# Splitting the load of source indices and opening two last sums from VectorE in a graph network kernel

### What is the reference?

```python
# layer 0
neighbor = segment_sum(edge_weight[:, None] * x[src], dst)
out = x @ W1.T + b1 + (neighbor + neighbor * x) @ W2.T + b2
out = leaky_relu(out, 0.2) / norm(out)
x1 = layernorm(x + out)
# layer 1
e = relu(attr @ ee_w1 + ee_b1) @ ee_w2 + ee_b2
h = (1 + eps) * x1 + segment_sum(x1[src] + e, dst)
h = relu(ln(h @ w1 + b1, g1, be1))      # 256 -> 1024
h = relu(ln(h @ w2 + b2, g2, be2))      # 1024 -> 1024
y = h @ w3 + b3                         # 1024 -> 256
result = layernorm(x1 + relu(ln(x1 + y, bn_g, bn_b)))
```

### What does the change do?

The load of src_all is split: columns 0 to 16 first, with a semaphore of their own that the first gathers wait for, and the other 408 columns behind the first attribute load. GpSimd waits for those after the first 17 gathers. For the last two blocks VectorE writes x1 + bias into the bank before the third layer's products (base_y), in place of ScalarE's fill with the bias (open_y) and VectorE's later add; the last block's sum is in ps_s in place of ps_y. Statistics and the first scaling read the bank directly (finish1_based). The last split of activations moves ahead of the second statistics of the block before.

```diff
-            sp.dma_start(src_all[:, :], src).then_inc(src_in, 16)
+            sp.dma_start(src_all[:, 0:TILES], src[:, 0:TILES]).then_inc(first_src_in, 16)
             ... dst, weight, we1 loads
             load_attr(0, 0)
+            sp.dma_start(src_all[:, TILES:BLOCKS * TILES], src[:, TILES:BLOCKS * TILES]).then_inc(src_in, 16)
 GpSimd
-            pool.wait_ge(src_in, 16)
+            pool.wait_ge(first_src_in, 16)
             ... 17 gathers
+            pool.wait_ge(src_in, 16)
 TensorE, layer3
-                        pe.wait_ge(y_open, b + 1)
+                        if isinstance(b, int) and b == LAST - 1:
+                            pe.wait_ge(y_based, 1)
+                        else:
+                            pe.wait_ge(y_open, b + 1)
 TensorE, last_blocks
-                    pe.wait_ge(y_open, BLOCKS)
+                    pe.wait_ge(y_based, 2)
...
-                            mm = three(ps_y[:, 0:D], [a2[:, a, k, :] for a in range(2)],
+                            mm = three(ps_s[:, 0:D], [a2[:, a, k, :] for a in range(2)],
 ScalarE, last_blocks
                     h_high(LAST)
-                    open_y(LAST - 1)
...
                     normalize(1, LAST, (1, LAST - 1))
-                    open_y(LAST)
                     last_relu()
 VectorE
+                def base_y(b):
+                    if b == LAST - 1:
+                        dve.wait_ge(bias_in[2], 16)
+                        dve.wait_ge(x1_in, 16 * LAST)
+                        bank = ps_y
+                    else:
+                        dve.wait_ge(x1_last_in, 16)
+                        bank = ps_s
+                    dve.tensor_tensor(bank[:, 0:D], x1_of(b)[:, :], bias_12[:, H:H + D], ALU.add).then_inc(y_based, 1)
+
+                def finish1_based(b):
+                    bank = ps_s if b == LAST else ps_y
+                    dve.wait_ge(y_done, b + 1)
+                    dve.bn_stats(fs[:, :], bank[:, 0:D]).then_inc(fin, 2)
+                    aggregate(fm[:, 0:2], fs[:, :], fin, FIN * b + 2)
+                    dve.wait_ge(fin, FIN * b + 3)
+                    dve.scalar_tensor_tensor(t[:, :], bank[:, 0:D], fm[:, 0:1], bng[:, :], ALU.subtract, ALU.mult)\
+                       .then_inc(fin, 1)
 VectorE, last_blocks
                     normalize(0, LAST, (1, LAST - 2))
+                    base_y(LAST - 1)
                     split(0, LAST, 0)
...
                     normalize(1, LAST - 1, (0, LAST))
+                    base_y(LAST)
                     stats(1, LAST, 0)
...
-                    finish1(LAST - 1)
+                    finish1_based(LAST - 1)
                     last_split(0)
                     last_split(1)
                     finish2(LAST - 1, 5, 7)
                     last_split(2)
-                    finish2(LAST - 1, 7, 10)
+                    finish2(LAST - 1, 7, 8)
                     last_split(3)
+                    finish2(LAST - 1, 8, 10)
                     finish3(LAST - 1)
-                    finish1(LAST)
+                    finish1_based(LAST)
```

More of the change, by code:

```diff
@@ L404, in gnn_program @@
             edges_in = ma("edges_in")
-            src_in, weight_in, we1_in = ma("src_in"), ma("weight_in"), ma("we1_in")
+            first_src_in, src_in = ma("first_src_in"), ma("src_in")
+            weight_in, we1_in = ma("weight_in"), ma("we1_in")
             idx_ready = [ma(f"idx_ready{c}") for c in range(3)]
@@ L600, in gnn_program @@
             y_open = m2("y_open")
+            y_based = m2("y_based")
             banks_written = m2("banks_written")
@@ L2583, in finish2 @@
                                                             ALU.add))
+                    if end >= 8 and first <= 7:
+                        step(b, 7, dve.scalar_tensor_tensor(v[:, :], v[:, :], 0.0, x1_of(b)[:, :], ALU.max, ALU.add))
                     if end == 10:
-                        step(b, 7, dve.scalar_tensor_tensor(v[:, :], v[:, :], 0.0, x1_of(b)[:, :], ALU.max, ALU.add))
                         step(b, 8, dve.bn_stats(fs[:, :], v[:, :]))
```

### Where does the old version spend its time?

One profiled execution on the slowest core, in us unless ns is written; L12 is line 12 of the kernel. 1 busy time (PEld: TensorE's weight loads), 2 busy tenths in 40 slices (PEclk: granted clock), 3 DMA queues, 4 the chain that ended last, 5 costly groups with the idle time before them and its releaser, 6 DMA issues.

```text
span 1130.2 us, 21147 instructions
## 1 busy us (share of the span) xinstructions
PE 1080.8 (96%) x5297; PEld 894.6 (79%) x5297; DVE 981.3 (87%) x2795; ACT 687.3 (61%) x1677; POOL 806.4 (71%) x840
## 2 busy tenths in 40 slices
PE   5899999999999999999899999999999999999996
PEld 4788777777777777777678888888888888888885
DVE  6899999999999999999878888888888888888865
ACT  4577777787777777667644455445544554455453
POOL 7777777777777777777677777777777777777710
PEclk9899999999999999999899999999999999999999
DMA  8456767766766656667877777777777777777720
GB/s 239 137 156 199 204 192 202 207 190 203 207 192 186 180 168 180 186 178 209 269 208 216 219 222 212 222 217 218 213 220 219 212 215 217 221 213 215 215 72 12
DMA packets 106089, 222.13 MB, mean 197 GB/s; under 512 B 20004, under 2 KB 57370, under 8 KB 106011
## 3 DMA queue, kind: packets, MB, share of 16 engines
q0 software_dynamic: 53408, 164.16, 51.2%
q1 hardware_dynamic: 52602, 57.11, 16.3%
HBM read 203.96 MB, written 17.23 MB: 196 GB/s over the span
## 4 chain that ended last, share of the span: by engine, by line
PE 68%; DVE 12%; POOL 9%; issue 7%; DMA 3%; ACT 1%; POOLq 0%; DVEq 0%; ACTq 0%
PE ps_z L1399 30%; POOL raw L989 8%; PE ps_e L1122 7%; PE ps_s L1343 7%; PE ps_y L1399 6%; PE ps_sum L1127 4%; PE ps_sum L1129 4%; DVE msg L2176 4%; PE ps_tr L1468 4%; DVE oh L225 3%; DVE msg L2182 3%; DMA raw<-in_x,src_all 2%; PE ps_w L1222 2%; PE ps_y L1348 1%; PE ps_d L1203 1%
## 5 line engine op out<-in xcount | busy, mean ns | idle before, releaser
L1045 POOL DMA_INDIRECT grow<-table_dram,src_all x401 | 393.1, 980 | 138.0 <-issue 111.9
L989 POOL DMA_INDIRECT raw<-in_x,src_all x399 | 379.0, 950 | 121.5 <-issue 103.3
L1399 PE MATMUL ps_z<-w_high,a 128*128 128x512 f32 x784 | 252.4, 393 | 0.5 <-DVE a L2539 0.5
L1122 PE MATMUL ps_e<-we,attr 65*128 65x256 f32 x832 | 224.7, 391 | 15.6 <-DVE msg L2182 13.0
L1127 PE MATMUL ps_sum<-msg,oh 128*128 128x512 f32 x464 | 227.0, 489 | 7.3 <-DVE msg L2182 7.0
L1671 ACT ACTIVATE msg<-raw,w_sb 128x256 fp32r<-128x256 f32 x416 | 193.7, 499 | 55.7 <-DMA raw<-in_x,src_all 47.2
L225 DVE TENSOR_SCALAR oh<-lane,rel 128x128 fp32r<-128x128 f32 x871 | 208.2, 299 | 17.2 <-DMA raw<-in_x,src_all 17.2
L1122 PEld LDWEIGHTS ps_e<-we,attr 65*128 65x128 f32 x832 | 152.5, 193 | 58.4 <-issue 34.4
L2176 DVE SCALAR_TENSOR_TENSOR msg<-raw,w_sb,msg 128x256 fp32r<-128x256 f32 x416 | 181.9, 474 | 8.7 <-ACT msg L1674 8.2
L1129 PE MATMUL ps_sum<-msg,oh 128*128 128x512 f32 x464 | 183.5, 395 | 0.0
L1399 PEld LDWEIGHTS ps_z<-w_high,a 128*128 128x128 f32 x784 | 147.3, 188 | 30.4 <-issue 0.9
(11 more groups left out here) (189 smaller groups left out, 1559.2 us busy)
## 6 DMA issues: line engine op xcount, KB each, us to landing
attr<-in_attrT SPq DMA_DIRECT2D x50, 192.0 KB
raw<-in_x,src_all POOLq DMA_INDIRECT x416, 3.1
grow<-table_dram,src_all POOLq DMA_INDIRECT x401, 3.7
w_raw<-in_m_w SPq DMA_DIRECT2D x48, 128.0 KB
table_dram<-table SPq DMA_DIRECT2D x23, 256.0 KB
attr<-in_attrT SPq DMA_DIRECT2D x24, 160.0 KB, 4.1
xs<-in_x SPq DMA_DIRECT2D x24, 128.0 KB
xTb<-in_xT SPq DMA_DIRECT2D x24, 128.0 KB, 2.6
```

Source lines behind the costliest of these rows:

```text
L989: pool.indirect_dma_start(out=raw[:, j, :], out_offset=None, in_=x, in_offset=bass.IndirectOffsetOnAxis(ap=src_all[:, q * TILES + j:q * TI ...
L1045: pool.indirect_dma_start(out=grow[:, j, :].bitcast(F32), out_offset=None, in_=table_dram, in_offset=bass.IndirectOffsetOnAxis(ap=src_all[ ...
L1122: mm = pe.matmul(ps_e[k % 3][:, (j - j0) * D:(j - j0 + 1) * D], attr[:, j * P:(j + 1) * P], we1[:, :], start=True, stop=True)
L1399: mm = pe.matmul(acc, left[a], right[b], start=False, stop=stop and a == 1, skip_group_check=True)
```

### How long did it take before?

| | |
|---|---|
| median of 3 runs | 1132.81 us (1131.92 to 1133.32) |
| profiled execution | 1132.02 us, span 1130.2 us |
| granted TensorE clock, mean | 0.991 |
| PE / DVE / POOL / ACT busy | 96% / 87% / 71% / 61% |
| chain that ended last | PE 68%, DVE 12%, POOL 9%, issue 7%, DMA 3% |

### Did it help?

The kernel needs nearly the same time, 0.20% less.

| | before | after |
|---|---|---|
| median of 16 runs each | 1131.70 us | 1129.02 us |
| ratio, 95% interval | | 0.9980 (0.9972 to 0.9988) |
| profiled execution | 1132.02 us | 1128.52 us |
| granted TensorE clock, mean | 0.991 | 0.994 |

The kernel is faster by 0.2%, 2.7 us by the medians. The predicted 1131.3 us is 1.5 us under the 1132.81 us that it started from; that start was the median of three runs, and over 16 runs the same kernel takes 1131.70.

The account below looks back on a forecast made before the run. It took GpSimd's gather queue to pace the start, and VectorE's res of the block before to set the last statistic: 1132.8 - 0.8 (end) - 0.7 (start) = 1131.3 us, range 1130.0 to 1132.7.

Parts of the forecast that it names:

- The end: Last blocks: with fill, add and later split order changed, the last statistic starts near 1122.5, not 1123.34: 0.8 us off.
- One step: Last blocks: without ScalarE's fill and one VectorE add, last ReLUs and first split start 0.4 us earlier.
- The two adds that were moved forward: Near the end: the new adds, 0.42 us each, fall into VectorE's idle stretches of 3.05 and 3.81 us.
- The start: First gathers: loading 8.5 KB in place of 212.5 KB lands about 1 us sooner; 0.7 us credited.
- The reason for taking off 0.3 us: Start: first message waits for a raw tile until 10.14, edge attributes until 10.17; only 0.7 of 1 us credited.
- The rival: Start: second source-column piece delays first blocks' inputs beyond the gather gain, carried to the end: about 1133.5 us; slower, chance 0.04.

### Why was the prediction right about the end and wrong about the time?

The main cause: the end of the changed kernel is 0.86 us shorter in every trace, and this is the part of the measured 2.7 us that is shown. From the last block's transposes to the last res it took 10.25 us in all executions with the change of the end (10.25, 10.26, 10.25, 10.26) and 11.1 us in all without it (11.11, 11.11, 11.10, 11.09). The three comparisons of the whole change gave ratios of 0.9980, 0.9988 and 0.9990, in the mean 0.9986, or 1.6 us; an estimate of its interval, from the three as independent measurements, is 1.0 to 2.2 us. So about 0.7 us are left for the earlier gathers, by subtraction, and some 1.1 us of the first comparison did not come again in two repeats. The parts timed alone gave 0.9998 for the start and 0.9996 for the end, together 0.7 us; each has an interval of about 1 us to either side, so this does not show that the whole is worth more than its parts, and does not exclude it.

The end, forecast at 0.8 us: right in the size and in what decides it. With the last split ahead of the statistics of the block before, TensorE no longer waited 0.45 us before its last products, and they ended 0.83 us earlier, counted from the transposes (6.13 after 6.96 us). Then the res of the block before set the start of the last statistic (1119.54, then 1119.86), where before TensorE's last product had set it; that statistic too came 0.83 us earlier (6.63 after 7.46 us). One step was too large: without ScalarE's fill and with one VectorE add less, the last ReLUs and the first split were to start 0.4 us earlier and started 0.23 and 0.21 us earlier, since the ReLUs then wait for the transposes (0.87 us) and the split for the ReLUs (0.15 us). The two adds that were moved forward fell into VectorE's idle time of 3.05 and 3.81 us and cost nothing: from 697 us before, 694 us after, to the last transposes all traces take 418.8 us. With only this part of the change the end took 10.26 us.

The start, forecast at 0.7 us of a load that lands 1 us sooner: the load landed 0.8 us sooner, the first gather began 0.84 us sooner, and the product between the stages came 0.74 us sooner in the mean of four traces than in the mean of three with the old start. The reason for taking off 0.3 us was a misreading: the first message and the first attribute product were said to wait for a raw tile and for the attributes, but their rows name VectorE's check of the edges, in both kernels, and they came only 0.06 us sooner. That 0.7 lies near 0.74 is therefore luck. The sign is backed by another run: with the first gather 4.97 us later the kernel took 1137.19 us in place of 1131.26, so GpSimd's queue of gathers does pace the first stage when it starts late. The size is not settled: the start alone gave 0.9998 (0.9989 to 1.0007), a gain of up to 1.2 us or a loss of up to 0.8 us, and executions of one kernel differ by as much as the effect. An earlier gather need not pay as a late one costs, because other limits are near in both kernels. The products that wait for the second attribute load began at 16.44 to 16.78 us in three traces with the old start, and at 15.68 us in one and 17.36 us in another of the changed kernel. Which limit ends last at the start differs between executions of one kernel.

The predicted time, 1131.3 us with a floor of 1130.0, against 1129.02: this is the step that failed. Two terms were mis-sized. First, the sum started from 1132.81 us, the median of three runs; 16 runs of the same kernel have a median of 1131.70, so 1.1 us of the 2.3 us miss was there before any change. The gain taken off, 1.5 us, is close to the 1.6 us of the three comparisons. Second, the range was drawn around the work alone and had no term for how much a measured median moves. Eleven runs of the unchanged kernel lay between 1129.40 and 1133.31 us, the longest ones at the lowest clocks (0.992 and 0.991 against 0.996). The medians of its batches were 1131.70, 1130.87, 1131.26 and 1130.16 us, and those of the changed kernel 1129.02, 1130.04 and 1129.47 us. The clock does not account for the latter, as the mean clocks of the three batches were 0.9944, 0.9943 and 0.9943. The repeats ran on different chips; whether that matters no run shows.

The extra 1.1 us of the first comparison stays open; its interval (0.9972 to 0.9988) holds the mean of the three, so chance is enough for it. In its two profiled executions 2.21 us of the difference came up between 545 us and the last blocks, where the work is the same but for the place of two adds, all of it before 700 us, and the granted clock from 540 to 600 us lacked 5.1 us before and 1.8 us after. No run shows this to be a work of the change: with the start alone changed the mean clock was 0.9936, of the unchanged kernel beside it 0.9938, and the end lies behind that stretch. The Trainium skill ("TensorE: Matmul & The Clock Gate", "Part 1: The HAM clock gate (the "warmup" mystery)") says that the moment at which the clock changes varies from run to run, since it is not aligned with the kernel's start; the traces agree, the unchanged kernel having 0.89 in one execution and 0.94 in another for the same 30 us. The rest of the spread of the stretch from there to the last transposes (568.63 to 571.86 us) comes up in its first 150 us and has no cause that these traces show, and a small steady effect of the change in it is not ruled out.

The rival, that the second piece of the source columns delays the first inputs (slower, 1133.5 us), did not come. The second attribute load was issued some 0.45 us later (10.14 after 9.69), but the first attribute product started at 10.12 us after 10.18, and the first product that sums messages at 18.83 to 20.58 us in the four traces with the split load, after 20.16 to 20.79 us in the three with the old start.

### What carries over to other kernels?

Where two parts of a change are worth under 0.1% each, read each from the distance between two rows that enclose it, not from the median: the end showed 0.86 us in every trace while its own timed ratio could not be told from 1. Before forecasting a time, ask how far the base itself may lie off (three runs here: 1.1 us), and widen the range by that. That a queue delays everything when it starts late does not show that an early start is repaid in full: look for the other limits beside it, and in more than one execution, since the chain that ends last at the start was not the same in two executions of one kernel.

### What did the runs show that was not expected?

A first gather 4.97 us later made the kernel 5.9 us slower by the medians (4.4 to 7.4), with the product between the stages 5.23 us later than in the first trace and 4.93 us later than in the mean of three; nothing in 540 us of first stage caught it up, though TensorE is busy for 96% of the span. And a stretch of about 570 us that is nearly the same in eight executions took from 568.63 to 571.86 us, more than the whole change brings: its first 150 us made all of that difference, and its last 418.8 us agreed within 0.05 us.
